# Second LayerNorm: transposes and copies emitted three tiles behind the statistics, with four buffers in place of two

**Profiler page.** One profiled execution on the slowest core, in us unless ns is written; L12 is line 12 of the kernel. 1 busy time (PEld: TensorE's weight loads), 2 busy tenths in 40 slices (PEclk: granted clock), 3 DMA queues, 4 the chain that ended last, 5 costly groups with the idle time before them and its releaser, 6 DMA issues.

```text
span 2654.6 us, 27390 instructions; the slowest of 8 cores (2600.7 to 2654.6 us)
## 1 busy us (share of the span) xinstructions
PE 2265.5 (85%) x10624; PEld 933.3 (35%) x10624; DVE 753.1 (28%) x913; ACT 683.3 (26%) x738; POOL 222.9 (8%) x233
## 2 busy tenths in 40 slices
PE   1778898888888858739989989989999999899997
PEld 0324432222222223324434434434444444444343
DVE  4534412222222213450230420500502304206018
ACT  2101038888887820021101001011011010010110
POOL 1021100000000000101111011011011110110100
PEclk9999988988888878859999999999999999999999
DMA  9496610000000063358558479298296584891943
GB/s 198 93 132 96 59 24 17 13 17 14 17 17 13 17 111 105 71 83 78 49 77 77 38 96 75 21 115 76 35 101 56 80 74 38 101 76 14 120 40 127
DMA packets 366109, 176.74 MB, mean 67 GB/s; under 512 B 342912, under 2 KB 347136, under 8 KB 361632
## 3 DMA queue, kind: packets, MB, share of 16 engines
q0 software_dynamic: 345680, 130.04, 46.5%
q1 hardware_dynamic: 20304, 44.95, 5.0%
HBM read 296.33 MB, written 8.65 MB: 115 GB/s over the span
## 4 chain that ended last, share of the span: by engine, by line
PE 76%; DMA 10%; DVE 9%; issue 3%; ACT 1%; DVEq 0%; SPq 0%; ACTq 0%; POOLq 0%
PE PS_C L205 22%; PE PS_A L205 21%; PE PS_B L205 19%; PE PS_D L205 10%; DMA arena<-uwt 5%; DVE arena L246 4%; DMA arena<-wq 2%; DMA arena<-xt 2%; DVE st L246 2%; DVE rrow L246 2%; DVE dscr L246 1%; PE PS_D L216 1%; PE PS_B L201 1%; PE PS_A L201 1%; DMA arena<-scr_r 1%
## 5 line engine op out<-in xcount | busy, mean ns | idle before, releaser
L205 PE MATMUL PS_A<-arena 128*128 128x512 bf16 (+1 forms) x2763 | 691.2, 396 | 117.5 <-DMA arena<-uwt 40.9
L205 PE MATMUL PS_C<-arena 128*128 128x512 bf16 (+1 forms) x2380 | 683.8, 403 | 107.5 <-DVE rrow L246 81.1
L205 PE MATMUL PS_B<-arena 128*128 128x512 bf16 (+1 forms) x2519 | 605.7, 383 | 2.8 <-ACT arena L233 1.7
L205 PEld LDWEIGHTS PS_A<-arena 128*128 128x128 bf16 (+1 forms) x2763 | 275.0, 100 | 536.1 <-issue 255.9
L205 PEld LDWEIGHTS PS_B<-arena 128*128 128x128 bf16 (+1 forms) x2519 | 246.4, 98 | 361.6 <-issue 87.1
L246 DVE TENSOR_TENSOR arena<-arena 128x1024 bf16<-128x1024 bf16 (+2 forms) x112 | 85.6, 764 | 924.8 <-ACT arena L233 923.2
L205 PE MATMUL PS_D<-arena 128*128 128x512 bf16 (+1 forms) x1258 | 327.9, 385 | 1.4 <-ACT arena L233 1.4
L205 PEld LDWEIGHTS PS_C<-arena 128*128 128x128 bf16 (+1 forms) x2380 | 179.6, 105 | 360.9 <-issue 253.2
L233 ACT ACTIVATE arena<-PS_A,gs2b 128x1024 bf16<-128x1024 f32 x64 | 71.2, 1113 | 874.7 <-PE PS_A L201 874.6
L233 ACT ACTIVATE arena<-PS_A 128x1024 bf16<-128x1024 f32 x171 | 185.5, 1085 | 100.7 <-PE PS_A L201 100.7
L233 ACT ACTIVATE arena<-PS_B 128x1024 bf16<-128x1024 f32 x171 | 185.6, 1085 | 32.5 <-PE PS_B L201 32.5
(11 more groups left out here) (53 smaller groups left out, 919.3 us busy)
## 6 DMA issues: line engine op xcount, KB each, us to landing
arena<-gwt POOLq DMA_DIRECT2D x64, 512.0 KB, 9.0
arena<-uwt POOLq DMA_DIRECT2D x64, 512.0 KB, 9.1
arena<-dwt POOLq DMA_DIRECT2D x64, 512.0 KB, 18.4
arena<-xt SPq DMA_DIRECT2D x24, 1024.0 KB, 8.4
arena<-wq POOLq DMA_DIRECT2D x32, 512.0 KB, 12.7
arena<-scr_r SPq DMA_DIRECT2D x64, 128.0 KB
out<-arena SPq DMA_DIRECT2D x8, 1024.0 KB, 3.9
arena<-wo POOLq DMA_DIRECT2D x1, 4096.0 KB, 31.0
```

What stands on the lines that cost most here:

```text
L205: e.matmul(o, ll, rr, start=a, stop=b, tile_position=t))
```

**Starting point.**

| | before |
|---|---|
| time, median of 2 runs | 2659.76 us (2658.69 to 2660.84) |
| profiled execution: its time | 2656.18 us |
| profiled execution: span of the slowest core (core 2) | 2654.6 us |
| spans of the 8 cores | 2600.7 to 2654.6 us |
| TensorE busy | 2265.5 us (85%) |
| VectorE busy | 753.1 us (28%) |
| ScalarE busy | 683.3 us (26%) |
| second LayerNorm (first sum to first gate matmul) | 1114.61 to 1183.53 us |

**Computes.**

```python
def _layernorm(x, axis=-1, eps=1e-5):
    m = jnp.mean(x, axis=axis, keepdims=True)
    v = jnp.var(x, axis=axis, keepdims=True)
    return (x - m) / jnp.sqrt(v + eps)
...
    x = x + _L0_attn_ref(_layernorm(x, axis=-1), Wq, bq, Wk, bk, Wv, bv, Wo, bo)
    x = x + _L0_ffn_ref(_layernorm(x, axis=-1), gate_w, gate_scale, up_w, up_scale, down_w, down_scale)
...
# _L0_ffn_ref: Wg, Wu, Wd = (w - 128) * scale[:, None], gate and up (8192, 2048), down (2048, 8192)
        g = jnp.einsum('bsh,ih->bsi', hidden_state, Wg)
        u = jnp.einsum('bsh,ih->bsi', hidden_state, Wu)
        h = jax.nn.silu(g) * u
        return jnp.einsum('bsi,hi->bsh', h, Wd)
```

**Modification.** The body of the loop over the 8 tiles is split in two functions, one for the statistics and the normalisation (ln2_compute) and one for transposes and copies (tr2_tile). They are emitted in a new order: statistics of tiles 0, 1, 2; then, for tile 3 to 7, first transposes and copies of the tile three before it and then the tile's statistics; last the transposes and copies of tiles 5, 6, 7. The bf16 buffer HB has four places instead of two, and there are four tensors of statistics, st0 to st3. The two new places (130 to 138 KB of the arena) hold weights of the output projection before and are free by then.

```diff
+        st2 = sbuf("st2", [P, 8], F32)
+        st3 = sbuf("st3", [P, 8], F32)
...
-        for tm in range(8):
-            par = tm % 2
-            st = st0 if par == 0 else st1
+        ST4 = [st0, st1, st2, st3]
+
+        def HBD(sl):
+            if sl < 2:
+                return bfv(174 * KB + sl * 4 * KB, D)
+            return bfv(130 * KB + (sl - 2) * 4 * KB, D)
+
+        def ln2_compute(tm):
+            st = ST4[tm % 4]
             v_wait(DVE, dve_x2[7])
             s_wait(DVE, dve_x2[7])
+            war_act = act_rstd2.get(tm - 4, 0)
+            war_dve = dve_norm2.get(tm - 4, 0)
+            if tm < 2:
+                war_act = max(war_act, act_rstd[14 + tm])
+                war_dve = max(war_dve, dve_norm1[14 + tm])
             d_n, _, dve_v, _, a_r = emit_ln(
-                X2(tm), st, XSQ2, HB(par),
-                war_sq_dve=dve_var2.get(tm - 2, 0),
-                war_st_act=max(act_rstd2.get(tm - 2, 0), act_rstd[14 + par]),
-                war_st_dve=max(dve_norm2.get(tm - 2, 0), dve_norm1[14 + par]),
-                war_hb_pe=pe_tr2.get(tm - 2, 0))
+                X2(tm), st, XSQ2, HBD(tm % 4),
+                war_sq_dve=dve_var2.get(tm - 4, 0),
+                war_st_act=war_act,
+                war_st_dve=war_dve,
+                war_hb_pe=pe_tr2.get(tm - 4, 0))
             dve_norm2[tm] = d_n
             act_rstd2[tm] = a_r
             dve_var2[tm] = dve_v
+
+        def tr2_tile(tm):
             t_mode("tr")
-            t_wait(DVE, d_n)
+            t_wait(DVE, dve_norm2[tm])
             for half in range(2):
                 t_wait(DVE, dve_tr2.get((tm - 1, half), 0))
                 for cc in range(8):
                     c8 = half * 8 + cc
                     t_trans(PS_TR[:, half * 1024 + cc * P:
                                   half * 1024 + (cc + 1) * P],
-                            HB(par)[:, c8 * P:(c8 + 1) * P], inc=(cc == 7))
+                            HBD(tm % 4)[:, c8 * P:(c8 + 1) * P],
+                            inc=(cc == 7))
...
+
+        for tm in range(3):
+            ln2_compute(tm)
+        for tm in range(3, 8):
+            tr2_tile(tm - 3)
+            ln2_compute(tm)
+        for tm in range(5, 8):
+            tr2_tile(tm)
```

**Outcome.** The kernel needs nearly the same time, 0.37% less.

| | before | changed |
|---|---|---|
| undisturbed executions, ratio to before | | 0.9963 (95% interval 0.9945 to 0.998) |
| median of all executions | 2665.04 us (42) | 2661.47 us (43) |
| profiled execution: time | 2656.18 us | 2650.68 us |
| profiled execution: span of the slowest core | 2654.6 us (core 2) | 2648.9 us (core 7) |
| second LayerNorm, first sum to first gate matmul, mean of the 8 cores | 69.03 us | 56.45 us |

A ratio of 0.9963 is 9.8 us of 2660 us (5 to 15 us by its interval). Applied to the 2659.8 us from which the prediction starts it gives 2650 us, where 2649 us (2643 to 2656) had been predicted.

The account below looks back on a forecast made before the run. VectorE's serial chain, 8.4 us a tile, was taken to bound the second LayerNorm. Its 12.2 us of waits less 1.5 us left gave 10.7 us: 2659.8 - 10.7 = 2649 us, range 2643 to 2656 us.

Parts of the forecast that it names:

- What bounded the stage: Second LayerNorm: VectorE's serial chain, 8.4 us a tile, stands idle 12.2 us in all, sixteen times, for transposes just fed.
- The wait for ScalarE stays: Second LayerNorm: VectorE's wait for ScalarE's Ln and Exp, 8.0 us in eight times, is not removed by the change.
- The drain of the last three tiles: End of second LayerNorm: three tiles drained in a row still leave about 1.5 us of VectorE's waits for transposes.
- The sum: Second LayerNorm: 12.2 us of waits for transposes less 1.5 us left in the drain, a gain of 10.7 us.
- The gain reaches the end: After the second LayerNorm: weight loads released by matmuls move with them, so the 10.7 us should reach the end.
- The feared loss at the weights: Feed-forward stage: cores collide differently on weights, seven uwt waits grow from 5.8 to about 8 us each, time 2665 us.

**Why the prediction was right, and what it mis-sized.**

**What bounded the stage: right.** The prediction said that VectorE's serial chain sets the second LayerNorm's length and that 12.2 us of it are idle time in front of its copies, while TensorE transposes the tile that was normalised just before. With the new order that wait fell to 1.2 to 1.4 us on every core and the stage from 69.03 to 56.45 us in the mean of the eight cores, that is by 12.6 us. This is the main cause of the measured gain. That the order does it was shown from both sides: with four buffers but the old order the wait was 12.2 us again and the stage 68.8 us; with the new order at a lag of two tiles and only the old two buffers the stage was 56.4 us and the time 0.9937 of before (0.9911 to 0.9963). The time fell by 9.8 us with the change (5 to 15 us by the interval of its ratio).

**The wait for ScalarE stays: right.** Ln and Exp lie between a tile's variance and its normalisation in either order. The wait was 8.0 us before and 7.8 us with the change.

**The drain of the last three tiles: right, a little too dear.** I put 1.5 us on it, it took 1.24 us (0.67 + 0.16 + 0.41).

**The sum: too small.** The prediction counted 12.2 - 1.5 = 10.7 us; the stage gave 12.6 us. That 10.7 lies so near the 9.8 us by which the time fell is no proof of the sum, since the interval of the time is 10 us wide. The term that was mis-sized is the 12.2 us. It is the listed idle time, and this is less than what a wait costs on this chain. An instruction that has to wait begins after its predecessor's recorded end, while one whose data are ready begins a little before that end. Before, the normalisation of the second tile was

```profile
1127.60 1.35 DVE L246 TENSOR_SCALAR arena<-arena,st 128x2048 bf16<-128x2048 f32 x1 [0.91 <-ACT st L233]
```

and the first copy started 2.72 us after it (1130.32), the second 0.85 us later. In the changed kernel the first copy starts 1.26 us after a normalisation of 1.35 us, and a copy of 0.69 us is followed at half of (1130.26 - 1129.06), 0.60 us later. That is (2.72 - 1.26) + (0.85 - 0.60) = 1.71 us a tile, of which the waits' list shows 1.38 + 0.16 = 1.54 us. The 0.17 us more, for two waits, make some 1.1 us for the 13 of 16 waits that went on the slowest core (my estimate).

A second part was outside the prediction. In the kernel before, one operation of the fifth tile starts late, on all eight cores alike:

```profile
1151.65 0.16 DVE L246 TENSOR_TENSOR st<-st 128x1 f32<-128x1 f32 x1
1152.27 0.16 DVE L246 TENSOR_TENSOR st<-st 128x1 f32<-128x1 f32 x1 [0.46 <-DVE st L246]
```

This makes its tile 0.35 us longer than its neighbours (8.84 against 8.49 us from sum to sum). No core of the changed kernel has it, and none with the old order and four buffers; what it waited for, no run here shows. From slowest core to slowest core the stage fell from 68.92 to 56.13 us, by 12.8 us: 11.0 us are listed waits for the transposes, 0.2 us for ScalarE, 0.35 us this late operation, and of the 1.25 us left the waits' unlisted cost explains 1.1 us.

The Trainium skill, page "VectorE: DVE Perf Modes", section "Two Vector instructions with no wait between them", says that a held instruction starts only when every earlier Vector instruction has finished; held is there one whose input or output begins in another group of 32 partitions than the last one did. The tensors here span all 128 partitions and so begin in the same group. That such an instruction starts before the end of the one in front agrees with the 1.26 us behind the normalisation of 1.35 us.

**The gain reaches the end: right within the scatter.** The prediction argued that the weight loads are released by TensorE's own matmuls and therefore move with them. Over four kernels, the stage and the time moved together: a stage 44.7 us longer than before made the time 43.7 us longer, one 12.6 us shorter made it 9.8 us shorter (5 to 15), one 12.7 us shorter made it 17 us shorter by its ratio (10 to 24), and one 26.8 us shorter made it 20 us shorter (14 to 26). The first excludes that most of such time is swallowed. None of them shows to the microsecond what arrives, and the last points to a loss of 1 to 13 us of its 26.8 us.

**The feared loss at the weights: not seen as an effect of the change.** The strongest way to the other side was that TensorE's seven later waits for uwt grow from 5.8 to 8 us each and eat the gain. In the one profiled execution the slowest core did measure more (waits of TensorE: total us, times, longest):

```profile
PE PS_A L207 <- DMA arena<-uwt: 49.5, 7, 10.3
```

That is 7.1 us each against 5.8 us (40.9 us on the slowest core before). But in the kernel with the old order and four buffers a core shows 49.2 us as well (core 3), at a stage of 68.7 us, and the kernel with a lag of two has 39.2 us at most. Three more sums a tile give 49.7 us at most, the sum over 64 columns 54.3 us. So the size varies between cores and executions of any order, and 40.9 against 49.5 us in one profile each is no effect of the change that these runs show. It matters for the time all the same: in these two profiles the slowest core's part behind the stage took 1471.1 us before and 1480.6 us with the change, and with a stage 12.8 us shorter the spans differ by only 5.7 us. This scatter is probably why the interval of the gain, 5 to 15 us, is wide beside a stage that was 56.1 to 56.8 us on all eight cores.

**What to carry to other kernels.**

When an engine of a serial chain stands before the product of another that it has only just fed, emit the consuming instructions one step of other work later; here a lag of two tiles with the existing two buffers was enough, since a tile's statistics take over 5 us and its transposes under 2 us. Read the worth of such a change from start-to-start distances on the engine that sets the pace, not from the listed idle times alone. Where the end is the slowest of eight cores that scatter, judge a gain of half a per cent by the length of the changed stage on every core, and ask separately, by kernels that stretch and shorten the stage, whether its time reaches the end.

**What the runs showed that was not expected.**

**The two cores of a pair often run apart.** In the changed kernel's profiled execution the rest after the stage took 1424, 1423, 1420 and 1425 us on cores 1, 2, 4 and 6, and 1476, 1477, 1462 and 1481 us on their partners 0, 3, 5 and 7. In each pair the faster core had reached the feed-forward stage 8 to 15 us ahead, counted from each core's own start. Such a lead isn't enough, though: in the kernel before, core 1 was 9 us ahead of core 0, and their rests were 1470.7 and 1471.5 us. In 30 undisturbed executions, 120 pairs, there was none in which both cores ended under 2612 us; in 88 exactly one did, in 32 neither, and of cores 1 and 2, which are not a pair, both did in 7 of the 30. The difference lies at one place of each group of eight blocks from the second on. Chain of waits of the changed kernel, core 7, in its second group (start, us, what):

```profile
1358.38 0.23 PE PS_B L203
...
1359.15 20.07 DMA arena<-uwt
1379.21 0.24 issue
1379.46 9.62 PE PS_A L207 x31
```

The first load of uwt behind the eight loads of dwt (one of gwt lies between) took 20.07 us, against a median of 8.7 us, and TensorE stood for 7.05 us. Core 4 of the same execution had only 5.8 us of such waits in the whole feed-forward stage (waits of TensorE: total us, times, longest):

```profile
PE PS_A L207 <- DMA arena<-uwt: 5.8, 2, 4.1
```

The Trainium skill, page "HBM Reference", section "Specifications (TRN2)", says that the two cores of a pair share one HBM domain and its bandwidth. The pairing in these runs agrees with that, but no run here took the partner's traffic away, so that the trailing core is slowed by its partner's loads is argued and not shown; the pair with 1470.7 and 1471.5 us doesn't fit a simple form of it.

**Standing costs TensorE twice.** Behind that wait the next 31 matmuls took 9.62 us instead of 6.85 us. Stretches of the changed kernel, core 7 (length, TensorE's busy time, its granted clock, DMA share, GB/s):

```profile
1371.50:1372.40 0.90, 0.90 (x5) 1.00 1.74 169
1372.50:1379.40 6.90, 0.00 (x0) 0.67 1.44 128
1379.50:1383.00 3.50, 3.50 (x9) 0.50 1.20 111
...
1163.50:1166.40 2.90, 2.72 (x24) 0.50 0.00 0
1166.40:1168.30 1.90, 0.71 (x10) 0.93 0.00 0
1168.30:1175.20 6.90, 6.89 (x32) 1.00 0.01 2
```

In the first three rows the clock is at its full 2.4 GHz before the wait, falls while the engine stands, and is at half, 1.2 GHz, for the first 3.5 us of matmuls behind it. The last three rows are the end of the second LayerNorm. The same end in the kernel before, core 2:

```profile
1180.40:1183.40 3.00, 1.86 (x16) 0.50 0.00 0
1183.50:1187.00 3.50, 3.47 (x9) 0.51 0.02 5
```

Before, the clock rose only inside the first gate matmuls, whose 31 took 7.8 to 9.8 us on the eight cores. With three tiles drained in a row, TensorE is busy for 2.72 of 2.90 us and the clock was up before the first gate matmul on three of eight cores (6.85 us for the 31), but on the other five, with the same transposes, they took 8.5 to 9.1 us; the profiles don't show why. On the three cores the clock rose inside the last eight transposes, and their last copy had no wait of 0.16 us: that is the difference between 1.2 and 1.4 us of waits left. With a drain of only two tiles none of eight cores was up in time (8.7 to 9.5 us). This is worth about 2 us where it happens, and it lies behind the stage, not in its 12.6 us. In the two kernels that stretched or shortened the stage but kept the drain of three tiles, the clock was up in time on seven and on eight of eight cores.
